# A ring of four query-weight tiles filled one chunk a step, and one order of work for all steps of a head

## The edit

- Query weights and kv weights are loaded and split apart. The query weights have four tiles of 128 x 4 x 512 (a ring), which the raw data, hi and lo of successive heads and the raw output weights share: at any time two hold the current head's hi and lo, the other two take the raw output weights and then the next head's hi and lo (lo is written over its raw data).
- The next head's query weights are split one chunk of 128 x 512 a step: hi on ScalarE at the end of steps b = 2 to 5, lo on GpSimd at the end of steps b = 3 to 6.
- The kv weights (128 x 4 x 256) are split by halves of 128 x 512: the first on ScalarE and VectorE at the end of step b = 6, the second on ScalarE and GpSimd at the start of step b = 7.
- Step b = 7 has the order of the other steps on TensorE, ScalarE, VectorE and GpSimd; its projection of queries follows the second scores.
- The loads move: next query weights at b = 0, next kv weights at b = 1, next output weights at b = 7 (before: all of wqkv at b = 0, output weights at b = 2).

```diff
+        with ExitStack() as names:
+            ring_in = [names.enter_context(nc.sbuf_tensor(f"ring_in{i}", [P, KT, QW], F32)) for i in range(4)]
+        ring = [sb(f"ring{i}", [P, KT, QW], F32R) for i in range(4)]
+        wkv_raw = sb("wkv_raw", [P, KT, 2 * D])
...
+        def wq_hi(g):
+            return ring[0 if g % 2 == 0 else 3]
+        def wq_lo(g):
+            return ring[1 if g % 2 == 0 else 2]
+        def wq_raw(g):
+            return ring_in[2] if g == 0 or g % 2 else ring_in[1]
+        def wo_raw(g):
+            return ring_in[3 if g % 2 == 0 else 0]
...
                 if g < HK - 1 and b == 0:
-                    sp.wait_ge(wqkv_lo_pool, (g + 1) * HALF_K)
-                    sp.wait_ge(wqkv_lo_dve, (g + 1) * HALF_K)
-                    sp.dma_start(wqkv_raw[:], wqkv[g + 1]).then_inc(wqkv_in, 16)
-                if g < HK - 1 and b == 2:
-                    sp.wait_ge(wo_lo_pool, (g + 1) * HALF_O)
-                    sp.wait_ge(wo_lo_dve, (g + 1) * HALF_O)
-                    sp.dma_start(wo_raw[:], wo[g + 1]).then_inc(wo_in, 16)
+                    load_wq(g + 1)
+                if g < HK - 1 and b == 1:
+                    sp.wait_ge(wkv_lo_pool, g + 1)
+                    sp.wait_ge(wkv_lo_dve, g + 1)
+                    load_wkv(g + 1)
+                if g < HK - 1 and b == B - 1:
+                    sp.wait_ge(projq_done, (g + 1) * B)
+                    load_wo(g + 1)
...
@@ TensorE, one step
                     scores(s, b, 1)
...
-                    if bn == 0:
-                        pe.wait_ge(o_lo, s)
-                        project_out()
-                    elif project_next:
-                        project_q(bn, None)
+                    project_q(bn, g if bn else g + 1)
                     scores(s, b, 2)
                     scores(s, b, 3)
-                    if bn == 0 and project_next:
-                        project_q(bn, g + 1)
-                    if project_next:
-                        project_kv(bn)
-                    if bn == 0:
-                        pass
-                    elif finish_before:
+                    project_kv(bn, g if bn else g + 1)
+                    if finish_before:
...
@@ ScalarE, one step
-                    if bn == 0 and project_next:
-                        split_wqkv(g + 1, (2, 3))
+                    if bn == 0:
+                        split_wkv(g + 1, 1)
...
-                    if project_next and bn:
-                        copy_q(s + 1)
+                    copy_q(s + 1)
                     exp(s, b, 2)
                     exp(s, b, 3)
-                    if project_next and bn == 0:
-                        copy_q(s + 1)
...
-                    if b == B - 2 and not last:
-                        split_wqkv(g + 1, (0,))
                     split_p(s, 4)
...
+                    if 2 <= b < 2 + KT and not last:
+                        split_wq(g + 1, (b - 2,))
                     if b == B - 2 and not last:
-                        split_wqkv(g + 1, (1,))
+                        split_wkv(g + 1, 0)
...
@@ VectorE, one step
-                    if bn == 0:
-                        split_o(s - 1)
                     maximum(s, b, 0)
-                    if finish_before and bn:
+                    if finish_before:
                         split_o(s - 1)
...
-                    if bn == 0:
-                        if project_next:
-                            split_wqkv(g + 1, (1,))
-                        inverse(s, 1)
-                        maximum(s, b, 2)
-                        maximum(s, b, 3)
-                        inverse(s, 2)
-                        inverse(s, 3)
-                        if project_next:
-                            rope_q2(s + 1, bn)
-                    else:
...
+                    maximum(s, b, 2)
+                    maximum(s, b, 3)
+                    inverse(s, 1)
+                    rope_q2(s + 1, bn)
+                    inverse(s, 2)
+                    inverse(s, 3)
...
                     if b == B - 2 and not last:
-                        split_wqkv(g + 1, (0,))
+                        split_wkv(g + 1)
...
@@ GpSimd, one step
-                    if b == B - 1 and not last:
-                        split_wqkv(g + 1, (1,))
+                    if b == B - 1:
+                        split_wkv(g + 1)
...
                     normalise(s, 0)
-                    if bn:
-                        rope_q1(s + 1, bn)
+                    rope_q1(s + 1, bn)
                     normalise(s, 1)
                     normalise(s, 2)
-                    if bn == 0 and project_next:
-                        rope_q1(s + 1, bn)
...
-                    if b == B - 2 and not last:
-                        split_wqkv(g + 1, (0,))
+                    if 3 <= b < 3 + KT and not last:
+                        split_wq(g + 1, (b - 3,))
```

More of the change, by code:

```diff
@@ L52 @@
 WARM = 14
-WQKV_POOL, WQKV_DVE = (0, 2), (1, 3)
+WQ_POOL_0, WQ_DVE_0 = (0, 2), (1, 3)
 WO_POOL, WO_DVE = (0, 3), (1, 2)
@@ L104, in cond_resid_kernel @@
         minus_half = sb("minus_half", [P, 1 + REP])
[L107 to L110, removed]
+        with ExitStack() as names:
+            ring_in = [names.enter_context(nc.sbuf_tensor(f"ring_in{i}", [P, KT, QW], F32)) for i in range(4)]
+        ring = [sb(f"ring{i}", [P, KT, QW], F32R) for i in range(4)]
+        wkv_raw = sb("wkv_raw", [P, KT, 2 * D])
+        wkv_hi = sb("wkv_hi", [P, KT, 2 * D], F32R)
+        wkv_lo = sb("wkv_lo", [P, KT, 2 * D], F32R)
         wo_hi = sb("wo_hi", [P, REP, HID], F32R)
         wo_lo = sb("wo_lo", [P, REP, HID], F32R)
+        def wq_hi(g):
[6 more added lines that the diff above has]
+            return ring_in[3 if g % 2 == 0 else 0]
         kv_raw = sb("kv_raw", [P, 2, CT, 2 * D])
@@ L155, in cond_resid_kernel @@
         b_b = [b_all[slot * PSIZE:slot * PSIZE + R + 1] for slot in range(NB)]
-        lw, lw_hi, lw_lo = wo_raw, wo_hi, wo_lo
+        lw, lw_hi, lw_lo = ring_in[3], wo_hi, wo_lo
         xT_hi, xT_lo = ([t[:, slot].rearrange("p (t n) -> p t n", t=KT) for slot in range(PT_SLOTS)] for t in (pT_hi, pT_lo))
@@ L168, in cond_resid_kernel @@
         places += [kv_raw[:, 1, 2 * i:2 * i + 2].rearrange("p t n -> p (t n)") for i in range(2)]
-        places += [flat[:, 0:HID], wqkv_raw[:, 0, 0:HID]]
+        places += [flat[:, 0:HID], ring_in[2][:, 0]]
         xT_b = [place.rearrange("p (t n) -> p t n", t=KT) for place in places]
@@ L174, in cond_resid_kernel @@
         key_t = flat[:, B * HALF:B * HALF + L]
-        key_pos = wo_raw[:, 0]
+        key_pos = ring_in[3][:, 0]
         squares_0 = [rot2[:, h * D:(h + 1) * D] for h in range(1 + REP)]
@@ L180, in cond_resid_kernel @@
         PAIR = 2 * P
[L181 to L186, removed]
+        spare = [t[:, :, :].rearrange("p k n -> p (k n)") for t in ring]
+        last_p = [[t[:, 0:NT * PAIR].rearrange("p (t n) -> p t n", t=NT) for t in spare[2 * i:2 * i + 2]] for i in range(2)]
+        last_o = [[t[:, NT * PAIR:(NT + 1) * PAIR] for t in spare[2 * i:2 * i + 2]] for i in range(2)]
         last_bank = [[ps_r[:, PROJ_Q], ps_r[:, PROJ_KV], ps_s[:, 0]], [ps_s[:, 1], ps_s[:, 2], ps_s[:, 3]]]
@@ L203, in cond_resid_kernel @@
         b_in = [sem(f"b_in{slot}") for slot in range(NB)]
-        wqkv_in = sem("wqkv_in")
+        wq_in = sem("wq_in")
+        wkv_in = sem("wkv_in")
         wo_in = sem("wo_in")
@@ L235, in cond_resid_kernel @@
         x1lo_ready = sem("x1lo_ready")
-        wqkv_hi_ready = sem("wqkv_hi_ready")
-        wqkv_lo_pool = sem("wqkv_lo_pool")
-        wqkv_lo_dve = sem("wqkv_lo_dve")
+        wq_hi_ready = sem("wq_hi_ready")
+        wq_lo_pool = sem("wq_lo_pool")
+        wq_lo_dve = sem("wq_lo_dve")
+        wkv_hi_ready = sem("wkv_hi_ready")
+        wkv_lo_pool = sem("wkv_lo_pool")
+        wkv_lo_dve = sem("wkv_lo_dve")
         wo_hi_ready = sem("wo_hi_ready")
@@ L305, in arrived, with wq_pool_count @@
             return 16 * (s // 2 + 1)
+        def wq_pool_count(g, k):
+            return HALF_K + (g - 1) * KT + k + 1
         def split3(pe, o, w_hi, w_lo, m_hi, m_lo, first, last):
@@ L314, in _, with load_wq, load_wkv, load_wo @@
         def _(sp):
+            def load_wq(g):
+                sp.dma_start(wq_raw(g)[:], wqkv[g][:, :, 0:QW]).then_inc(wq_in, 16)
+            def load_wkv(g):
+                sp.dma_start(wkv_raw[:], wqkv[g][:, :, QW:WCOLS]).then_inc(wkv_in, 16)
+            def load_wo(g):
+                sp.dma_start(wo_raw(g)[:], wo[g]).then_inc(wo_in, 16)
             def store_pages(s):
@@ L345, in _ @@
                 sp.dma_start(xT_b[b], xT[b]).then_inc(xT_in[b], 16)
-            sp.dma_start(wqkv_raw[:], wqkv[0]).then_inc(wqkv_in, 16)
+            load_wq(0)
+            load_wkv(0)
             sp.wait_ge(a_in, 16 * B)
@@ L356, in _ @@
             load_blocks(0)
-            sp.wait_ge(wqkv_lo_pool, HALF_K)
-            sp.wait_ge(wqkv_lo_dve, HALF_K)
+            sp.wait_ge(wq_lo_pool, HALF_K)
```

(76 more changed lines are left out.)

## What the kernel has to compute

```python
x = x + (x @ W.T + b + 2 * (x @ A[slot].T) @ B[slot].T)      # first layer, adapters chosen by batch
q, k, v = x @ Wq.T, x @ Wk.T, x @ Wv.T                       # 32 query heads, 8 kv heads
q, k = rope(rmsnorm(q, q_norm_w), pos), rope(rmsnorm(k, k_norm_w), pos)
k_all = concat([k_cache[block_table], k]); v_all = concat([v_cache[block_table], v])   # 512 + 128 keys
scores = where(valid, q @ k_all.T / sqrt(128), -1e30)
x = x + (softmax(scores) @ v_all) @ Wo.T
```

## The kernel as it stood

| what | value |
| --- | --- |
| time, median of 3 runs | 1157.25 us (1156.42 to 1157.66) |
| profiled execution: own time | 1156.68 us |
| profiled execution: span | 1154.6 us |
| granted TensorE clock | 0.997 |
| TensorE matmul busy | 1129.3 us (98%) |
| VectorE busy | 891.6 us (77%) |
| GpSimd busy | 826.5 us (72%) |
| ScalarE busy | 803.5 us (70%) |
| chain of waits by engine | PE 80%, DVE 9%, ACT 4%, POOL 4% |

### One profiled run, no edit

How to read it: one execution, slowest core, us unless ns; L and a number is a source line. 1 busy time by engine, 2 the same in 40 slices (tenths; PEclk the granted TensorE clock), 3 DMA queues, 4 the chain that set the end, 5 groups by cost and what they waited for, 6 DMA issues and landing times.

```text
span 1154.6 us, 19963 instructions
## 1 busy us (share of the span) xinstructions
PE 1129.3 (98%) x6663; PEld 991.2 (86%) x6663; DVE 891.6 (77%) x2105; ACT 803.5 (70%) x2082; POOL 826.5 (72%) x1093
## 2 busy tenths in 40 slices
PE   8899999999999999999999999999999999999998
PEld 6578888888888888888888888888888888888887
DVE  7687777877787778777788777887778877787776
ACT  4367767766767767776677676786677767777665
POOL 6867767866777677776687667777677766876753
PEclk9999999999999999999999999999999999999999
DMA  7544321441333432442234333144224323223310
GB/s 246 128 130 108 74 63 48 129 101 46 74 72 93 111 74 47 119 110 63 48 74 118 85 74 74 37 128 110 60 52 114 81 81 74 64 47 73 74 56 28
DMA packets 185806, 97.77 MB, mean 85 GB/s; under 512 B 138340, under 2 KB 171620, under 8 KB 183656
## 3 DMA queue, kind: packets, MB, share of 16 engines
q1 hardware_dynamic: 175832, 62.15, 22.3%
q0 software_dynamic: 9728, 34.08, 10.1%
q10 hardware_dynamic: 144, 0.26, 0.1%
HBM read 77.60 MB, written 18.87 MB: 84 GB/s over the span
## 4 chain that ended last, share of the span: by engine, by line
PE 80%; DVE 9%; ACT 4%; POOL 4%; DMA 1%; issue 1%; SPq 0%; DVEq 0%; POOLq 0%
PE ps_r L308 11%; PE ps_r L309 11%; PE ps_r L310 11%; PE ps_s L523 10%; PE ps_o L308 6%; PE ps_s L308 6%; PE ps_s L309 6%; PE ps_s L310 6%; PE ps_o L310 6%; PE ps_o L309 6%; PE ps_r L444 2%; DVE prob L945 2%; ACT prob L682 1%; POOL rs L1108 1%; POOL wqkv_lo L1147 1%; ACT pT_hi L695 1%
## 5 line engine op out<-in xcount | busy, mean ns | idle before, releaser
L682 ACT ACTIVATE prob<-prob,neg_max,rs 128x640 f32<-128x640 f32 x256 | 236.5, 924 | 145.8 <-DVE neg_max L951 145.8
L945 DVE CUSTOM_DVE_ANT_0 prob<-ps_s,mask 128x640 f32<-128x640 f32 x256 | 209.1, 817 | 120.7 <-PE ps_s L310 118.1
L1102 POOL TENSOR_SCALAR prob<-prob,inv_sum 128x640 f32<-128x640 f32 x191 | 211.8, 1115 | 64.1 <-DVE inv_sum L956 62.4
L811 DVE TENSOR_TENSOR pT_lo<-ps_s,pT_hi 128x512 fp32r<-128x512 f32 x252 | 161.6, 683 | 21.9 <-ACT pT_hi L695 21.2
L309 PE MATMUL ps_r<-wqkv_lo,x1T_hi 128*128 128x512 f32 (+1 forms) x512 | 173.4, 339 | 0.0
L308 PE MATMUL ps_r<-wqkv_hi,x1T_hi 128*128 128x512 f32 (+1 forms) x512 | 173.3, 338 | 0.0
L310 PE MATMUL ps_r<-wqkv_hi,x1T_lo 128*128 128x512 f32 (+1 forms) x512 | 173.1, 338 | 0.0
L695 ACT ACTIVATE pT_hi<-ps_s 128x512 fp32r<-128x512 f32 x252 | 137.1, 600 | 44.8 <-PE ps_s L523 44.7
L523 PEld LDWEIGHTS ps_s<-eye,prob 128*128 128x128 f32 x1260 | 144.8, 140 | 21.2 <-ACT prob L687 4.3
L523 PE MATMUL ps_s<-eye,prob 128*128 128x128 f32 x1260 | 159.9, 273 | 2.8 <-ACT prob L687 2.7
L308 PE MATMUL ps_s<-kT_hi,qT_hi 128*128 128x320 f32 x512 | 158.9, 310 | 0.6 <-DVE row_max L945 0.3
(11 more groups left out here) (202 smaller groups left out, 2856.4 us busy)
## 6 DMA issues: line engine op xcount, KB each, us to landing
k_bounce<-kv_raw SPq DMA_DIRECT2D x64, 256.0 KB, 2.6
k_blocks<-k_bounce SPq DMA_DIRECT2D x256, 64.0 KB, 4.2
wqkv_raw<-wqkv SPq DMA_DIRECT2D x8, 1536.0 KB, 8.2
wo_raw<-wo SPq DMA_DIRECT2D x8, 1024.0 KB, 6.4
out<-acc SPq DMA_DIRECT2D x7, 256.0 KB, 2.6
wo_raw<-WT SPq DMA_DIRECT2D x4, 256.0 KB, 4.4
acc<-x SPq DMA_DIRECT2D x1, 1024.0 KB, 5.4
kv_raw<-kv,idx POOLq DMA_INDIRECT x64, 4.9
```

What stands on the lines that cost most here:

```text
L682: nc.scalar.activation(prob[:, h], prob[:, h], ACT.Exp, scale=rs[:, b % 2, h:h + 1], bias=neg_max[:, h:h + 1], accum_out=row_sum[:, h:h + ...
L811: return v.tensor_tensor(dst, whole, hi.bitcast(F32), ALU.subtract)
L945: v.tensor_tensor_reduce(out=prob[:, h].rearrange("p (a n) -> p a n", a=2), in0=ps_s[:, 2 * (h % 2):2 * (h % 2) + 2, 0:NH], in1=mask[:, b] ...
L1102: q.tensor_scalar(prob[:, h], prob[:, h], inv_sum[:, h:h + 1], 1.0, ALU.mult, ALU.mult).then_inc(prob_pool, 1)
```

## Timing with the edit

Change in run time: -1.3%.

The changed kernel takes 1141.88 us (median of four, 1141.58 to 1142.03) beside 1156.84 us for the kernel before in the same session (1155.66 to 1157.66): ratio 0.9871, 95% interval 0.9858 to 0.9883, 15 us less. The profiled execution took 1141.58 us, its span 1139.4 us at a granted clock of 0.996; before it was 1154.6 us.

The account below looks back on a forecast made before the run. The prediction took TensorE as the bound where the change acts. Seven last steps shortened by 2.2 us each give 15.4 us, 1157.25 - 15.4 = 1141.9 us; it predicted 1141.5 us, range 1138.5 to 1146.5.

Parts of the forecast that it names:

- the sum: A head's last step falls from 18.96 to 16.75 us: 2.2 us a head, 15.4 us for seven heads, giving 1141.9 us.
- What bounds the kernel, and the length of a step: TensorE bounds the kernel where the change acts; common steps take 16.70 to 16.78 us, a head's last step 18.96 us.
- The new last step carries about what the step with two output-weight splits does: A head's new last step loads GpSimd about like that step (14.24 us there, lasting 16.78), so runs at common pace.
- a late vector side: In a head's last step, the 1.86 us lo split delays the 1.82 us scale factors, so TensorE waits; no separate gain given.
- leaves its copy and rope no matmuls to hide behind: In a head's last step, the query projection after all scores leaves its copy and rope uncovered; no separate size given.
- The way to the other side: GpSimd's chunks ending steps b = 3 to 6 delay scale factors: 28 steps lose 0.6 us each, 1159 us; no own chance.
- The prologue's separate loads and shorter splits: At the kernel's start, separate loads and six shorter ScalarE splits may cost some tenths of a us; left out.

## Afterwards

### Why the sum came out right and its cause only in part

The main cause of the gain: in the old last step of each head the query projection came after all four scores, and the copy, rope, remainders and accumulation behind it (4.8 us of ScalarE and VectorE work in series) were longer than the matmuls left to cover them. With the next head's weights split early the projection can stand behind the second scores as in every other step, and TensorE no longer waits. The two steps around a head's end lost 2.23 us; with the splits spread and the old order kept they still lose 1.50. That kernel took 1151.2 us, against 1141.9 us with both parts of the change and 1157.7 us with neither.

- **What bounds the kernel, and the length of a step: right.** The prediction took TensorE as the bound, 16.75 us for a common step and 18.96 us for a last one. After the change the last step took 16.74 us and the common ones did not move.
- **The sum, 2.2 us times seven heads = 15.4 us, 1141.9 us: right.** Counted from one set of query transposes to the next it is 2.23 us a head, 15.6 us, and the medians differ by 15.0. It held since it was a difference of two step lengths from the trace and the change removed both suspected causes at once, so that their weights did not enter the number. They would have entered it for either part of the change alone.
- **The new last step carries about what the step with two output-weight splits does, and so runs at the common pace: right.** GpSimd has 14.13 us there (14.24 in that other step), with no wait of TensorE.
- **The cause, "a late vector side: the lo split of 1.86 us ends only just before the scale factors": the step that failed, in its weight.** That split left out alone gave 4.9 us of 15. Set behind the scale factors it made the kernel slower, 1162.1 us, as GpSimd's next split then held up VectorE's, which took 2.59 us instead of 0.95. It did sit on the chain, but so did VectorE's own split in the last step (4.6 us when left out), and leaving out either alone brought the distance between the query transposes down from 18.10 to the same 17.37 us. That is the floor which the order sets, and all that the splits' timing was worth by itself is 0.73 us a head, 5.1 us in all (the kernel with early splits and the old order gained 6.5).
- **The query projection after all scores "leaves its copy and rope no matmuls to hide behind": right, and undervalued.** The prediction named it second and gave it no size. It is the larger term, 1.50 us a head once the splits are early. About half of it, 0.78 us, is a collision: GpSimd's and VectorE's rope products start together once the copy is there, and VectorE's second product took 1.5 us instead of 0.42. With GpSimd's product cut to one column the kernel with the old order took 1146.8 us. Whether the query projection's late place alone costs this, or also the output projection's early one, stays open, as no run separates the two.
- **That one part can't be had without the other was not said.** With the new order and the chunks split as late as before the kernel took 1160.6 us, since the projection then waits 2.1 us for its weights in each last step.
- **The way to the other side, 0.6 us lost in each of the 28 steps that got a GpSimd chunk: did not happen.** The steps behind such a chunk take 16.74 us in every head. At one such boundary the chunk ends at 582.46 us, and GpSimd then waits 1.29 us for ScalarE's squares, which the scale factors need; in the kernel before it waited for them at common steps too, up to 2.6 us.
- **The prologue's separate loads and shorter splits, left out of the sum: small.** In the profiled executions of the kernels before and after, the second query transposes differ by 0.8 us the wrong way (76.67 after, 75.87 before). In the two executions of the kernel before with one split left out, whose prologue is unchanged, they came at 76.85 and 78.04 us, so 0.8 us is within the scatter.

### What to carry to other kernels

Compare the length of the odd step with its neighbours and count how often it comes: that sum is firmer than any reading of why it is longer. It holds only if the change removes the whole excess: with the new order but late weights the same step grew, from 18.10 to 19.42 us between transposes. Then, before moving work off a late engine, lay out the serial work behind the last matmul that feeds it and the matmuls left to cover that. If the first is longer, relieving the late engine helps only down to that floor; beyond it the order has to change, and the main worth of the early preparation is that it permits this. When two removals each give the same time, something else sets a floor, and the next removal of that kind is worth nothing.

### What the runs showed of the hardware

A VectorE operation with both inputs in SBUF waited out a GpSimd subtraction or product that had started before it. The rows of POOL and DVE in the kernel before, in a last step:

```profile
594.42 1.85 POOL L1147 TENSOR_TENSOR wqkv_lo<-wqkv_raw,wqkv_hi 128x768 fp32r<-128x768 f32 x1
```

```profile
594.49 0.81 DVE L945 CUSTOM_DVE_ANT_0 prob<-ps_s,mask 128x640 f32<-128x640 f32 x1
...
595.55 1.27 DVE L811 TENSOR_TENSOR kT_lo<-k_turned,kT_hi 128x512 fp32r<-128x512 f32 x1
```

The remainder of k (both inputs in SBUF) took 1.27 us, where it takes 0.67 alone, and ended at 596.82, 0.55 us after GpSimd's split (596.27). The maximum that lay wholly beside the same split, with one input in PSUM, took its usual 0.81 us. With GpSimd's first split moved behind the scale factors, VectorE's split took 2.59 us instead of 0.95 and ended 0.8 us after GpSimd's (602.45 and 601.64). It also goes the other way: the scale factors on GpSimd took 1.82 us in the kernel before, with VectorE's split beginning 0.03 us ahead of them, and 1.04 us after the change. In each of these cases the blocked operation's end comes after the other's end by its own length less 0.12 to 0.15 us; it did not run at half speed beside it.

It is not so beside every GpSimd operation. After the change VectorE's split of the kv weights, two inputs in SBUF, starts 0.19 us into the scale factors on GpSimd and takes 0.69 us all the same, and it ends 0.16 us before them:

```profile
584.02 1.04 POOL L1138 TENSOR_TENSOR rs<-ssb,minus_half 128x4 f32<-128x4 f32 x1
```

```profile
584.21 0.69 DVE L850 TENSOR_TENSOR wkv_lo<-wkv_raw,wkv_hi 128x512 fp32r<-128x512 f32 x1 [0.55 <-ACT wkv_hi L662]
```

So the scale factors were held up by VectorE but did not hold it up. The scale factors are a tiny operation (128x4); why they do not block stays open.

The Trainium skill, "SBUF — State Buffer", section "Who interferes with whom", states that a VectorE instruction with two SBUF inputs contends with a GpSimd instruction that reads SBUF, that the shared ports are an exclusive lock, and that the order of issue decides who blocks. The trace agrees for the remainder of k and the split (1.27 us instead of 0.67, 2.59 instead of 0.95). Beside the scale factors, which read SBUF too, it does not (0.69 us, unchanged), and there the measurement decides.
